# Summing the probabilities of two key tiles on GpSimd before the ones matmul, in a gated cross-attention and expert kernel

### What does this kernel compute?

```python
q = (query @ Wq + bq).reshape(B, Nq, H, D).transpose(0, 2, 1, 3)
k = (key_value @ Wk + bk).reshape(B, Nkv, H, D).transpose(0, 2, 1, 3)
v = (key_value @ Wv + bv).reshape(B, Nkv, H, D).transpose(0, 2, 1, 3)
attn = jnp.einsum('bhqd,bhkd->bhqk', q, k) * scale
attn = jnp.clip(attn, -CLAMP, CLAMP)
attn = jax.nn.softmax(attn, axis=-1)
x = jnp.einsum('bhqk,bhkd->bqhd', attn, v).reshape(B, Nq, Cq)
# outside: query is the layernorm of x, key_value the context
x = x + jnp.tanh(g_xattn[0]) * (x_attention @ Wo + bo)
x = x + jnp.tanh(g_ffn[0]) * experts(layernorm(x))
```

### What does the change do?

On GpSimd, after the clip of every second key tile, one `tensor_tensor` adds the probability buffers of the two tiles into a new buffer `two`. TensorE runs the values' strips for every tile as before, the strips of ones for every second tile, over `two`. ScalarE waits for the sum of the pair too before it overwrites a probability buffer. The turned scores come 24 steps after the scores (22 before) and the weighing 7 steps after them (5 before). The normalisation's four VectorE instructions are spread over three steps. The fills stand at other steps, and the layernorm of the next batch five to seven steps earlier.

```diff
@@ -103,18 +103,18 @@
     BT = CT * GT
     SLOTS, QUADS = 3, 3
     STACK = 3 * 16
-    TURN, WEIGH, NORM = 22, 5, 1
+    TURN, WEIGH, NORM = 24, 7, 1
     FLOOR = -CLAMP + 64.0
     UP = 2.0 ** -10
     EXP_FLOOR = math.exp(-64.0)
     HALVES = ((0, 0), (0, 2), (1, 0), (1, 2))
     assert T == 4 and HG == 4 and CT == 4 and CKT == 3
 
-    PLAN = [((0, 1, 3), "q", 1, 0), ((4, 5, 7), "k", 1, 0), ((11, 13), "v", 1, 0)]
+    PLAN = [((0, 1, 3), "q", 1, 0), ((4, 5, 7), "k", 1, 0), ((8, 9), "v", 1, 0)]
     PLAN += [((16, 17, 19), "q", 2, 0), ((20, 21, 23), "k", 2, 0), ((24, 25, 27), "q", 3, 0), ((28, 29, 31), "k", 3, 0)]
-    PLAN += [((32, 33), "v", 2, 0), ((35, 36), "v", 3, 0)]
-    PLAN += [((s,), "x", c, 1) for c, s in enumerate((37, 39, 40, 41))] + [((s,), "c", c, 1) for c, s in enumerate((43, 44, 45))]
-    PLAN += [((47, 48, 49), "q", 0, 1), ((51, 52, 53), "k", 0, 1), ((60, 61), "v", 0, 1)]
+    PLAN += [((s,), "x", c, 1) for c, s in enumerate((30, 32, 34, 38))]
+    PLAN += [((35, 36), "v", 2, 0), ((37, 39), "v", 3, 0)] + [((s,), "c", c, 1) for c, s in enumerate((40, 42, 46))]
+    PLAN += [((41, 43, 44), "q", 0, 1), ((48, 49, 51), "k", 0, 1), ((60, 61), "v", 0, 1)]
     HEAD = [("x", c) for c in range(CT)] + [("c", c) for c in range(CKT)] + [("q", 0), ("k", 0), ("v", 0)]
     later = [(tuple(b * BT + s for s in steps), kind, n, b + ahead) for b in range(B) for steps, kind, n, ahead in PLAN if b + ahead < B]
     later += [((g * GT + GT + 1,), "m", g, 0) for g in range(GROUPS)]
@@ -144,7 +144,7 @@
     def uses(g, slots):
         return g // slots + 1
 
-    LAST = TILES + TURN + WEIGH + NORM + 2
+    LAST = TILES + TURN + WEIGH + NORM + 4
 
     with ExitStack() as ctx:
         sb, ps, sem = make_pools(nc, ctx)
@@ -176,6 +176,7 @@
         over2 = sb("over2", [GT, P])
         shift = [sb(f"shift{i}", [GT, P], F32R) for i in range(2)]
         prob = [sb(f"prob{i}", [P, HG, S]) for i in range(QUADS)]
+        two = sb("two", [P, HG, S])
         sumT = sb("sumT", [P, S])
         rinv = sb("rinv", [P, S // D])
         rinvT = sb("rinvT", [P, S])
@@ -218,6 +219,7 @@
         turn_full = sem("turn_full")
         exp_done = sem("exp_done")
         clipped = sem("clipped")
+        paired = sem("paired")
         weighed = sem("weighed")
         norm = sem("norm")
         att_done = sem("att_done")
@@ -295,7 +297,7 @@
                     write_parts(i)
                 for i in read_at.get(s, []):
                     stack(i)
-                u = s - TURN - WEIGH - NORM - 1
+                u = s - TURN - WEIGH - NORM - 3
                 if u >= 0 and u % GT == GT - 1:
                     g = u // GT
                     sp.wait_ge(att_done, g + 1)
@@ -312,6 +314,10 @@
             def clip(n):
                 pool.wait_ge(exp_done, (n + 1) * HG)
                 pool.tensor_scalar(prob[n % QUADS][:], prob[n % QUADS][:], 1.0, EXP_FLOOR, ALU.min, ALU.max).then_inc(clipped, 1)
+                if n % 2:
+                    pool.wait_ge(clipped, n + 1)
+                    pool.wait_ge(weighed, n - 1)
+                    pool.tensor_tensor(two[:], prob[(n - 1) % QUADS][:], prob[n % QUADS][:], ALU.add).then_inc(paired, 1)
 
             for i in range(SLOTS):
                 pool.memset(f32(ks[i][R3:R3 + 1, :, :]), -1.0).then_inc(minus_made, 1)
@@ -319,7 +325,7 @@
             pool.wait_ge(keep["made"], MADE)
             deviation(0)
             for s in range(LAST):
-                if s % BT == 16 and s // BT + 1 < B:
+                if s % BT == 10 and s // BT + 1 < B:
                     deviation(s // BT + 1)
                 u = s - TURN
                 if 0 <= u < TILES and u % HG == HG - 1:
@@ -405,11 +411,13 @@
                         pe.wait_ge(att_done, g)
                 for j in range(HG):
                     h = g % CT * HG + j
-                    pe.matmul(att_bank[j * D:(j + 1) * D, :], v[:, k, h * D:(h + 1) * D], prob[n % QUADS][:, j, :],
+                    last = pe.matmul(att_bank[j * D:(j + 1) * D, :], v[:, k, h * D:(h + 1) * D], prob[n % QUADS][:, j, :],
                               start=(k == 0), stop=(k == T - 1))
-                for j in range(HG):
-                    last = pe.matmul(sum_bank[j * D:(j + 1) * D, :], ones[:, 0:D], prob[n % QUADS][:, j, :],
-                                     start=(k == 0), stop=(k == T - 1))
+                if k % 2:
+                    pe.wait_ge(paired, n // 2 + 1)
+                    for j in range(HG):
+                        last = pe.matmul(sum_bank[j * D:(j + 1) * D, :], ones[:, 0:D], two[:, j, :],
+                                         start=(k == 1), stop=(k == T - 1))
                 last.then_inc(weighed, 1)
 
             pe.wait_ge(keep["made"], MADE)
@@ -479,6 +487,7 @@
                         act.wait_ge(w_low, 2 + n)
                     if j == 0 and n >= QUADS:
                         act.wait_ge(weighed, n - QUADS + 1)
+                        act.wait_ge(paired, (n - QUADS) // 2 + 1)
                     act.wait_ge(turn_full, u + 1)
                     act.activation(prob[n % QUADS][:, j, :], turn_bank[u % 2][:], ACT.Exp).then_inc(exp_done, 1)
                 for i in at_step.get(s, []):
@@ -546,13 +555,17 @@
                 dve.wait_ge(score_full, s + 1)
                 dve.tensor_reduce(top[g % 2][:, n:n + 1], score_bank[s % 2][:], AX_X, ALU.max).then_inc(top_done, 1)
 
-            def normalise(g):
+            def denominators(g):
                 dve.wait_ge(weighed, (g + 1) * T)
                 dve.transpose(sumT[:], sum_bank[:]).then_inc(norm, 1)
                 dve.wait_ge(norm, 3 * g + 1)
                 dve.reciprocal(rinv[:], sumT[:].rearrange("p (q d) -> p q d", d=D)[:, :, 0]).then_inc(norm, 1)
+
+            def turn_denominators(g):
                 dve.wait_ge(norm, 3 * g + 2)
                 dve.transpose(rinvT[:], rinv[:].unsqueeze(2).to_broadcast([P, S // D, D])).then_inc(norm, 1)
+
+            def normalise(g):
                 dve.wait_ge(norm, 3 * g + 3)
                 if g >= 2:
                     dve.wait_ge(att_out[g % 2], 16 * (g // 2))
@@ -580,7 +593,11 @@
                     row_max(s)
                 u = s - TURN - WEIGH - NORM
                 if 0 <= u < TILES and u % GT == GT - 1:
-                    normalise(u // GT)
+                    denominators(u // GT)
+                if 0 <= u - 1 < TILES and u % GT == 0:
+                    turn_denominators(u // GT - 1)
+                if 0 <= u - 2 < TILES and u % GT == 1:
+                    normalise(u // GT - 1)
                 for i in at_step.get(s if s < 0 else s - 1, []) if s else []:
                     if FILLS[i][1:] == ("q", 0, 0):
                         weights_low(2)
@@ -593,14 +610,14 @@
                         dve.tensor_tensor(nan_acc[:, b * CT:(b + 1) * CT], qsum[:], ksum[:], ALU.mult).then_inc(nan_sum, 1)
                 b, q = s // BT + 1, s % BT
                 if 0 <= s and b < B:
-                    if q in range(9, 9 + T):
-                        layernorm_stats(b, q - 9)
-                    if q == 14:
+                    if q in range(4, 4 + T):
+                        layernorm_stats(b, q - 4)
+                    if q == 9:
                         layernorm_sums(b)
-                    if q == 28:
+                    if q == 21:
                         layernorm_deviation(b)
-                    if q in range(29, 29 + T):
-                        layernorm(b, q - 29)
+                    if q in range(22, 22 + T):
+                        layernorm(b, q - 22)
 
 
 def projection(nc, keep, early, x, attn_dram, rows_dram):
```

### What did one profiled run look like?

One profiled execution on the slowest core, in us unless ns is written; L12 is line 12 of the kernel. 1 busy time (PEld: TensorE's weight loads), 2 busy tenths in 40 slices (PEclk: granted clock), 3 DMA queues, 4 the chain that ended last, 5 costly groups with the idle time before them and its releaser, 6 DMA issues. The chain is left out here.

```text
span 2052.4 us, 27135 instructions
## 1 busy us (share of the span) xinstructions
PE 1836.4 (89%) x10318; PEld 1360.4 (66%) x10318; DVE 1194.1 (58%) x2040; ACT 747.1 (36%) x1395; POOL 476.4 (23%) x295
## 2 busy tenths in 40 slices
PE   3899999999999999868983899989999999989897
PEld 3555555555555555236653798888887988877896
DVE  3767676767676766458964645545374545556421
ACT  2344444444444444422210433422242433333320
POOL 1133232323232322333421201212121203030001
PEclk9999999999999999979995899999999999999999
DMA  6444444444445434153314552423142324232200
GB/s 200 129 138 130 133 131 138 132 131 131 126 134 138 131 89 134 32 195 123 123 62 60 199 187 85 137 72 130 64 137 85 114 87 137 87 131 100 84 21 31
DMA packets 142203, 237.45 MB, mean 116 GB/s; under 512 B 33095, under 2 KB 37703, under 8 KB 142032
## 3 DMA queue, kind: packets, MB, share of 16 engines
q1 hardware_dynamic: 132176, 205.97, 33.4%
q0 software_dynamic: 9888, 29.48, 4.2%
HBM read 176.35 MB, written 71.63 MB: 121 GB/s over the span
## 5 line engine op out<-in xcount | busy, mean ns | idle before, releaser
L547 DVE TENSOR_REDUCE top<-score_bank 128x1 f32<-128x512 f32 x512 | 346.5, 687 | 271.9 <-PE score_bank L383 271.6
L483 ACT ACTIVATE prob<-turn_bank 128x512 f32<-128x512 f32 x512 | 299.6, 597 | 377.1 <-PE turn_bank L394 375.6
L314 POOL TENSOR_SCALAR prob<-prob 128x2048 f32<-128x2048 f32 x128 | 242.6, 1895 | 559.0 <-ACT prob L483 559.0
L1338 ACT ACTIVATE gel<-up_bank,b1s 128x384 f32<-128x384 f32 x256 | 149.1, 582 | 488.1 <-PE up_bank L1232 467.1
L383 PE MATMUL score_bank<-ks,qs 96*128 96x512 f32 x512 | 230.2, 451 | 38.2 <-DVE top L547 21.2
L1430 DVE CAST hh<-gel 128x768 fp32r<-128x768 f32 x128 | 71.7, 560 | 307.7 <-ACT gel L1338 306.5
L1232 PE MATMUL up_bank<-gTh,w1l 128*128 128x256 f32 (+1 forms) x1024 | 187.6, 306 | 41.9 <-issue 29.7
L383 PEld LDWEIGHTS score_bank<-ks,qs 96*128 96x128 f32 x512 | 97.6, 191 | 176.6 <-issue 103.5
L394 PE MATMUL turn_bank<-qs,ks 97*128 97x512 f32 x512 | 206.4, 405 | 6.8 <-DMA qs<-shift_dram 4.3
L1232 PEld LDWEIGHTS up_bank<-gTh,w1l 128*128 128x128 f32 x1024 | 158.7, 195 | 47.7 <-issue 32.3
L1232 PE MATMUL up_bank<-gTh,w1h 128*128 128x256 f32 (+1 forms) x1024 | 185.2, 304 | 2.2 <-issue 2.2
(11 more groups left out here) (197 smaller groups left out, 2594.9 us busy)
## 6 DMA issues: line engine op xcount, KB each, us to landing
w1s<-in_L_ffn_w SPq DMA_DIRECT2D x32, 1024.0 KB, 5.0
w2s<-in_L_ffn_w SPq DMA_DIRECT2D x32, 1024.0 KB, 5.2
qs<-parts_q SPq DMA_DIRECT2D x96, 256.0 KB, 4.0
ks<-parts_k SPq DMA_DIRECT2D x96, 256.0 KB, 4.9
xn<-in_x SPq DMA_DIRECT2D x8, 1024.0 KB, 6.4
parts_q<-qh SPq DMA_DIRECT2D x32, 256.0 KB, 2.1
parts_q<-ql SPq DMA_DIRECT2D x32, 256.0 KB, 2.2
parts_k<-kh SPq DMA_DIRECT2D x32, 256.0 KB, 2.7
```

The source lines that it names most:

```text
L314: pool.tensor_scalar(prob[n % QUADS][:], prob[n % QUADS][:], 1.0, EXP_FLOOR, ALU.min, ALU.max).then_inc(clipped, 1)
L483: act.activation(prob[n % QUADS][:, j, :], turn_bank[u % 2][:], ACT.Exp).then_inc(exp_done, 1)
L547: dve.tensor_reduce(top[g % 2][:, n:n + 1], score_bank[s % 2][:], AX_X, ALU.max).then_inc(top_done, 1)
L1338: act.activation(gel[f % 2][:, half * HALF:(half + 1) * HALF], up_bank[n % 2][:, 0:HALF], ACT.Gelu, bias=b1s[:, c * FT + f:c * FT + f + 1] ...
```

### How long did it take before?

| | us |
|---|---|
| median of 3 executions | 2049.9 |
| lowest and highest | 2043.12, 2054.79 |
| profiled execution, its own time | 2054.1 |
| span of its trace | 2052.4 |
| last ones matmul of the attention starts at | 885.3 |
| TensorE busy over the span | 1836.4 (89%) |
| VectorE busy | 1194.1 (58%) |
| ScalarE busy | 747.1 (36%) |
| GpSimd busy | 476.4 (23%) |

### What was predicted before the run?

TensorE was taken to set the attention's pace; 58 + 12 + 5 - 25 - 4 = 46 us less gave about 2004 us, taken as 2007 for VectorE waits laid bare, range 1985 to 2034.

### Did it help?

Slower: a run takes 4.8% more time than it did.

The changed kernel takes 2147.6 us (median of 4; 2143.4 to 2150.3) where the kernel before takes 2049.9: a ratio of 1.0477, interval 1.0441 to 1.0513. Its profiled execution has a span of 2141.6 us. The whole loss lies in the attention: the last multiplication of the normalisation starts at 887.7 us in the trace of before and at 981.9 in the one of after, 94 us later, and what stands behind it takes 1164.7 us before and 1159.7 after.

What follows compares the result with a forecast made beforehand.

Steps and rivals of the forecast that it cites:

- Half the strips: TensorE in the attention: strips of ones run for 64 key tiles in place of 128, counted as 58 us less.
- a wait of the exponentials, 25 us: ScalarE, every second key tile: exponentials wait for the pair before, 3 us a batch, 25 us in eight.
- the five steps: TensorE beside that wait: two matmuls of some 0.4 us each step and one light weighing of 0.9, about 5.2 us.
- some 2.5: Wait in us at the window without fills, steps 55 to 59, behind the pair's 7.0 us of clip and add.
- 3 us for all of its waits: VectorE waits that a faster TensorE lays bare: forecast taken as 2007 us in place of about 2004.
- The context transposes, set apart, stop waiting: TensorE: transposes two to four steps apart no longer wait for VectorE's low parts; 12 counted of 13.8 us.
- The split normalisation gives back 5 us: Normalisation over three steps holds row maxima up less: 5 us back, of waits of 11.0 and 7.3.
- Four more steps of pipeline cost 4 us: Attention pipeline: four more steps were counted as 4 us added.
- the order only as a gain: Fills put into the exponentials' wait windows close the gap in six or seven of eight; transposes set apart save 12 us.
- The strongest way to slower: GpSimd add takes some 7.5 us beside a busy VectorE; 64 windows cost 83 us, time 2090; slower had chance 0.06.
- its 2.4 us: Extra length of the GpSimd add beside a busy VectorE; windows take up half, said to be 1.3 us more each.

### Why was the prediction wrong?

The prediction was 2007 us, range 1985 to 2034, with 0.88 for faster; the kernel takes 2147.6, 97.7 us more than before.

The main cause of the loss is twofold, the add with 70 us and the new schedule (fills and lags) with 74, set against 50 us of gain, all measured at the attention's end, each row on top of those before it (one trace each; differences of under some 10 us are not clear of the spread between executions):

| part | us of attention |
|---|---|
| half the strips of ones, alone in the kernel before | -50 |
| new order of fills, with the split normalisation | +24.5 |
| lags of 24 and 7 steps on top of that | +49.5 |
| the add on GpSimd | +70.4 |
| sum, and the two traces | +94 |

1. **Half the strips: 58 us were counted off.** Right in mechanism; alone in the kernel before they shorten the attention by 50 us (887.7 to 837.5).
2. **The add costs a wait of the exponentials, 25 us, and nothing else.** This is one of the two steps that failed. The size of the wait was right: with a fourth probability buffer in the changed kernel the attention is 24 us shorter. Its working was looser than its result: the five steps come to 4.9 us by its own terms and not 5.2, and its wait of "some 2.5" us is 2.1 (7.0 less 4.9). But the prediction took VectorE as unharmed by the add, with 3 us for all of its waits. During the 4.57 us of an add, three of VectorE's instructions that have all their inputs in SBUF stand still: the layernorm's subtract-and-scale takes up to 4.2 us for 0.54, the shift up to 4.0 for 0.21, the product of the sums of queries and keys 3.5 in the median for 0.15; without the add, on the same schedule, they take at most 0.72, 0.22 and 0.33. In the changed kernel TensorE waits 23.0 us for normalised outputs, from 90 to 882 us, where without the add it waits 7.8, and 15.7 us for row maxima where without it it waits 0.8. With these instructions moved to ScalarE, GpSimd and PSUM inputs, and the add kept, the attention is 41 us shorter; with a fourth buffer too, 80 us, and the whole takes 2066.7 us. With the add left out it is 70 us shorter. How the 41 us divide between the end of the lengthening and the ordinary work that VectorE is rid of was not measured. The trace of before had the sign of it: one shift of 1.84 us for 0.21, ended with the clip of 1.90 us that ran beside it.
3. **The context transposes, set apart, stop waiting, 12 us off.** Wrong. In the changed kernel TensorE waits 17.7 us for the context's low parts, for 16.1 before. The transposes are spread out, but a projection now stands in between and takes the bank that a transpose filled one step earlier: 14 waits of 1.6 us at most in place of 7 of up to 2.3. With the old order of fills, the long lags and the split normalisation, without the add, these waits are 1.6 us in all: it is the lags or the split that take them away, and the new order that brings others.
4. **The split normalisation gives back 5 us.** Not settled: in the changed kernel without the add, the waits for row maxima fall from 18.3 to 0.8 us, and 7.8 us of new ones come, of the weighing for the later output. The split was not run alone, and no shorter attention shows it.
5. **Four more steps of pipeline cost 4 us, and the new order of fills costs nothing.** This is the other step that failed. The 4 us hold with the old order of fills: there the long lags, with the split normalisation, leave the attention 4 us behind half the strips alone. The new order costs 24.5 us with the old lags, and beside it the long lags cost 49.5: the prediction priced the two apart, and the order only as a gain. The stacked queries are sent later (those that matter here at step 24 in place of 23), ScalarE waits about 2 us for that transfer before it can read the next projection out of its bank, and the new order had put a transpose at step 30 inside the keys' projection, so that this projection needs that very bank. TensorE waits some 3 us once a batch, where with the old lags it waits 1.9 at most. With the transpose moved from step 30 to 32 (and the next to 33), without the add, the attention is 28 us shorter, 911.5 to 883.9.
6. **TensorE's clock was not in the sum.** The attention from 90 us on, in the kernel with half the strips alone, in the changed kernel without the add, and in the changed kernel (length, TensorE's busy time, and its granted clock behind the other engines' busy times):

```profile
...
90.00:832.00 742.00, 692.44 (x3852) 408.22 (x3852) 516.60 (x917) 372.59 (x716) 246.06 (x138) 0.98 0.47 129
...
```

```profile
...
90.00:906.00 816.00, 735.19 (x3874) 426.42 (x3874) 509.75 (x917) 374.90 (x721) 247.07 (x139) 0.94 0.43 118
...
```

```profile
...
90.00:976.00 886.00, 757.01 (x3882) 430.78 (x3882) 589.17 (x918) 376.76 (x722) 539.40 (x203) 0.92 0.40 109
...
```

The same matmuls, within the few records that are missing, keep TensorE busy for 692, 735 and 757 us at mean clocks of 0.98, 0.94 and 0.92. So of the 144 us from the first to the last, 65 are slower work and 79 are waits: 43 and 31 of the schedule, 22 and 48 of the add. These lie inside the parts above and do not come on top. One case: behind a wait of 3.00 us, scores take 0.63 us for 0.40.
7. **The strongest way to slower was an add of 7.5 us beside a busy VectorE.** It saw the two engines meet, but with GpSimd as the one held up, and half of its 2.4 us is 1.2 and not 1.3. The add took 4.57 us, less than the 5.12 counted, and VectorE was held up; the time came out on that side by another way.

What stays open: of the 49.5 us of the lags beside the new fills, the one moved transpose gives back 28; the rest (ScalarE's wait for the weighing before it reads the values of the next batch, 19.7 us in that trace, is a candidate, though the same 19.7 us stand with the old fills, where the long lags cost 4) was not isolated. Nor was what the new fills cost with the old lags, 24.5 us: TensorE waits 15.2 us there for the normalised outputs before it weighs, for 0.6 with half the strips alone.

### What carries over to other kernels?

Before work is given to an idle GpSimd, list what VectorE does with all inputs in SBUF beside it: a `tensor_scalar` or a `tensor_tensor` among them may last until the GpSimd instruction ends, and on an engine that runs in order everything behind it is late. Where fills take two PSUM banks in turn, by the order of their last parts, a small fill set inside a long one changes the bank of every later fill; write out which fill each one waits for before an order is changed. Price a longer lag together with the transfers that it delays, and count a wait of TensorE of some 3 us as more than its length, since its clock may fall behind it.

### What did the runs show of the hardware?

- A VectorE `tensor_scalar` of 16x128 elements, 0.21 us by itself, waits for the end of a GpSimd add as a large one does: 4.02 us at the longest, and 0.22 in the same schedule without the add. So does a `tensor_tensor` of 128x4 with both inputs in SBUF (3.54 us in the median for 0.15). What begins inside an add, at least 1.2 us before its end, and is not lengthened: row maxima (65, at most 0.69 us), a 128x512 transpose out of SBUF (8, at most 0.70), and instructions with an input in PSUM (at most 0.71).
- It is not only the add: in before, one shift of 32 began 0.13 us behind a clip of 1.90 us and took 1.84 us.
- Behind one wait of TensorE of 3.00 us its mean granted clock was 0.60 in the next 4 us, part of them at 1.2 GHz; behind another of 2.95 us, in the same trace, it stayed at 1.00.
